# Graph attention in float32: a unit's weighing in three runs of 3, 3 and 2 key tiles, the output projection alone in the fourth place

**Profiler page.** The page is one execution under the profiler, slowest core; times in us unless marked ns, Lnnn a source line. Parts: engine busy times, 40 slices in busy tenths (PEclk is TensorE's granted clock), DMA queues, the critical chain, the costliest instruction groups (busy, mean ns, idle before and its releaser), DMA issues.

```text
span 3819.0 us, 85989 instructions
## 1 busy us (share of the span) xinstructions
PE 3774.8 (99%) x33280; PEld 2578.2 (68%) x33280; DVE 2538.1 (66%) x5124; ACT 2166.6 (57%) x3607; POOL 1313.2 (34%) x1158
## 2 busy tenths in 40 slices
PE   7999999999999999999999999999999999999998
PEld 6888888888876666666666666666666666666665
DVE  5344433443438777777777777777777777777775
ACT  3232232222317766667666676666766767667674
POOL 0000000000005445444454444544445444454443
PEclk9999999999999999999999999999999999999999
DMA  6544545445455555555555555555555555555552
GB/s 237 194 184 162 199 179 183 184 170 192 187 171 155 152 149 160 148 155 156 148 160 148 155 156 148 161 147 155 155 149 160 147 156 155 149 159 148 155 155 87
DMA packets 295023, 617.84 MB, mean 162 GB/s; under 512 B 29201, under 2 KB 61969, under 8 KB 294673
## 3 DMA queue, kind: packets, MB, share of 16 engines
q1 hardware_dynamic: 294672, 613.01, 53.2%
HBM read 411.57 MB, written 201.33 MB: 160 GB/s over the span
## 4 chain that ended last, share of the span: by engine, by line
PE 70%; DVE 0%; DMA 0%; issue 0%; ACT 0%; DVEq 0%; SPq 0%
PE o_ps L765 25%; PE s_ps L736 19%; PE t_ps L750 15%; PE y_ps L777 10%; DMA k_hl<-qk_scratch 0%; DVE probs L672 0%; DVE pT L683 0%; DVE xy L696 0%; ACT probs L630 0%; DVE oT_lo L690 0%; ACT oT_hi L645 0%; DVE low L672 0%; DVE recip L678 0%; DVEq L60 0%; SPq L60 0%
## 5 line engine op out<-in xcount | busy, mean ns | idle before, releaser
L604 POOL TENSOR_SCALAR probs<-probs,recip 128x1024 f32<-128x1024 f32 x1024 | 1154.6, 1128 | 2473.0 <-DVE recip L678 2473.0
L672 DVE CUSTOM_DVE_ANT_0 probs<-s_ps,mask 128x1024 f32<-128x1024 f32 x1024 | 1245.9, 1217 | 60.2 <-PE s_ps L736 60.1
L630 ACT ACTIVATE probs<-probs,low 128x1024 f32<-128x1024 f32 x1024 | 1182.6, 1155 | 2.0 <-DVE low L672 1.9
L636 ACT COPY pT<-t_ps 128x512 f32<-128x512 f32 x1024 | 602.2, 588 | 779.6 <-PE t_ps L750 769.6
L683 DVE COPY pT<-t_ps 128x512 f32<-128x512 f32 x1024 | 697.8, 681 | 513.1 <-PE t_ps L750 494.4
L765 PE MATMUL o_ps<-pT,v_sb 128*64 128x512 f32 x4096 | 992.8, 606 | 0.9 <-DVE pT L683 0.9
L750 PEld LDWEIGHTS t_ps<-ident,probs 64*128 64x128 f32 x16384 | 631.7, 138 | 489.1 <-issue 419.2
L750 PE MATMUL t_ps<-ident,probs 64*128 64x64 f32 x16384 | 701.4, 225 | 5.8 <-DVE pT L683 4.5
L736 PE MATMUL s_ps<-k_hl,q_hh 64*128 64x512 f32 x4096 | 684.7, 412 | 6.1 <-PEq L94 4.2
L765 PEld LDWEIGHTS o_ps<-pT,v_sb 128*64 128x64 f32 x4096 | 249.5, 136 | 365.6 <-issue 339.6
L363 DVE SCALAR_TENSOR_TENSOR lo_out<-qk_ps,bqk,hi_out 128x1024 fp32r<-128x1024 f32 x128 | 164.3, 1284 | 434.7 <-ACT hi_out L274 434.7
(11 more groups left out here) (60 smaller groups left out, 3867.3 us busy)
## 6 DMA issues: line engine op xcount, KB each, us to landing
k_hl<-qk_scratch SPq DMA_DIRECT2D x512, 256.0 KB, 4.5
qk_scratch<-hi_out SPq DMA_DIRECT2D x128, 512.0 KB, 2.6
qk_scratch<-lo_out SPq DMA_DIRECT2D x128, 512.0 KB, 2.6
q_hh<-qk_scratch SPq DMA_DIRECT2D x256, 256.0 KB, 4.0
q_ll<-qk_scratch SPq DMA_DIRECT2D x256, 256.0 KB, 4.2
v_sb<-v_scratch SPq DMA_DIRECT2D x128, 512.0 KB, 4.2
v_scratch<-v_out SPq DMA_DIRECT2D x64, 512.0 KB, 2.9
xy<-in_x SPq DMA_DIRECT2D x128, 256.0 KB, 2.6
```

The costliest lines, as they stand in the source:

```text
L604: nc.gpsimd.tensor_scalar(probs[:, j, :], probs[:, j, :], recip[:, j:j + 1], 1.0, ALU.mult, ALU.mult).then_inc(normed, 1)
L630: nc.scalar.activation(probs[:, j, :], probs[:, j, :], ACT.Exp, bias=low[:, j:j + 1], scale=-1.0, accum_out=total[:, j:j + 1]).then_inc(ex ...
L636: nc.scalar.copy(pT[:, slot, hd, :, (2 * qt + 1) * HD:(2 * qt + 2) * HD], t_ps[1][:, :].rearrange("p (t n) -> p t n", t=T)).then_inc(kept[ ...
L672: nc.vector.tensor_tensor_reduce(probs[:, j, :], s_ps[k % 2][:, :], mask[:, qt, :], 1.0, 3.0e38, ALU.add, ALU.min, low[:, j:j + 1]).then_i ...
```

**Timings so far.**

- median of 3 runs: 3818.89 us
- profiled execution, its own time: 3820.75 us
- profiled execution, span: 3819.0 us
- TensorE matmuls busy (PE): 3774.8 us, 99%
- TensorE weight loads busy (PEld): 2578.2 us, 68%
- VectorE busy (DVE): 2538.1 us, 66%
- ScalarE busy (ACT): 2166.6 us, 57%
- GpSimd busy (POOL): 1313.2 us, 34%
- weighing matmuls (o_ps, L765): 992.8 us busy, 4096 instructions
- output projection (y_ps, L777), first two of its three groups: 214.0 and 200.7 us busy, 512 instructions each
- granted TensorE clock, mean of the span: 0.998

**Computes.**

```python
h = relu(layernorm(x))                               # x: 16 x 1024 x 512
q, k, v = (h @ W + b).reshape(b, n, H, HD)           # for Wq, Wk, Wv; H = 8, HD = 64
scores = einsum('bqhd,bkhd->bhqk', q, k) / sqrt(HD)
scores = scores + (1 - adj) * -1e9                   # adj: 1024 x 1024
attn = softmax(scores)
out = einsum('bhqk,bkhd->bqhd', attn, v).reshape(b, n, d)
return x + out @ Wo + bo
```

**Change tried.** The weighing of a unit is given three places rather than four, the projections move two steps ahead, and the places of the store of y and the load of the next x follow.

```diff
-    V_AT, Y_AT, X_AT = 3, 6, 7
-    OUT_STEP = 4
+    V_AT, Y_AT, X_AT = 3, 4, 5
+    OUT_STEP = 2
     US = 2 * PAIRS
     BT = UT * US
-    OUT_AT = {52: (0, 0), 60: (0, 1), 4: (1, 2), 12: (1, 3), 20: (1, 4), 28: (1, 5), 36: (1, 6), 44: (1, 7)}
-    WEIGH_AT = {4: (0, 1), 6: (2, 3), 8: (4, 5), 10: (6, 7)}
+    OUT_AT = {50: (0, 0), 58: (0, 1), 2: (1, 2), 10: (1, 3), 18: (1, 4), 26: (1, 5), 34: (1, 6), 42: (1, 7)}
+    WEIGH_AT = {4: (0, 1, 2), 6: (3, 4, 5), 8: (6, 7)}
     TAKE_BACK, TAKE_AT = divmod(max(WEIGH_AT) + 1 + UT, UT)
```

**Predicted.** TensorE was taken to set the pace, busy 3774.8 of 3819.0 us. Saving 19 us from one weighing run less per unit and 4 us from the projection's seam gave 3819 - 23 = 3796 us, range 3787 to 3806.

**After the run.** About level: a run takes 0.37% less time than it did.

The changed kernel takes 3804.39 us (median of 6 runs, 3803.59 to 3808.23), the kernel before 3819.05 us (median of 6 runs): a ratio of 0.9963, 95% interval 0.9951 to 0.9976, or 14.7 us less. The profiled executions are 3819.0 and 3802.6 us long, 16.4 us apart; that of the kernel before was 1.7 us slower than its median.

A forecast was written before the change was run, and what follows sets the result against it.

The forecast's parts named there:

- one weighing run less per unit: TensorE's attention sequence: three weighing runs instead of four save 0.15 us in each of 128 units, 19 us.
- the projection's new place: Rival named after the measurement: the gain comes from the output projection standing two steps earlier; 3804 us with four runs.
- the evenness of the four places: Rival named after the measurement: the gain comes from four more even pairs of steps, not fewer runs; no chance given.
- The 4 us that I gave the projection's seam: TensorE behind the output projection: 0.09 us seam, perhaps smaller when transposes follow; 0 to 12 us more saved, counted as 4.
- I expect no new waits: VectorE has about 4 us of work per pair of steps; the shortest pair stays about 4.45 us, so no waits added.
- The strongest way to the other side: Three-tile run starves VectorE, which delays the short pair behind: 0.3 us per unit, 3838 us; slower by over 0.2%: 0.04.

**Why the prediction was right, and which terms were not.**

The forecast was 3796 us, with 3787 to 3806 as its range; 3804.39 us was measured, 14.7 us faster where 23 had been forecast. Nearly all of it comes from two terms: 19 us saved, which was in the sum, and 5 us lost in the first batch, which was not; 14 us together.

**The main cause: one weighing run less per unit, 0.15 us each.** This step was right. A seam is the time that TensorE loses where one kind of matmul follows another. The prediction read the seam of a weighing run as its 1.87 us less four matmul pairs at 0.43 us, 0.15 us, and forecast 128 x 0.15 = 19 us. The units became 20.60 us long instead of 20.75: the three runs of a unit take 7.32 us, where the four took 7.48. Over 121 units, from the first projection of the first batch to one shortly before the end, the two traces differ by 17.7 us. That it is the run and not the projection's new place is shown: with the projection moved and four runs kept, and with the addition of y left at its step, the kernel took 3818.7 us, as before (ratio 0.9997, 0.9987 to 1.0006). That it is not the evenness of the four places is shown too: with the places as changed and one run split in two, it took 3842.04 us, 38 us more than the change: 0.30 us per unit, of which 0.16 is the seam of the run split off, and the rest seams that it makes beside itself.

Why a run costs 0.15 us to leave is shown only as far as the loads go: behind scores, which use the array in tiles of 64 x 128 as the transposes do, the transposes' weights are loaded early; behind a weighing, in tiles of 128 x 64, the loads idle for 0.81 us and begin as the transposes do; behind the projection, in 128 x 128, the seam is 0.09 us. The Trainium skill, "TensorEngine Tiling (Array Packing)", section Tiling Modes, says that changing the tiling mode, and not just the tile, drains TensorE. The rows agree: a gap of 0.15 and of 0.09 us at these two changes of form, none between scores and transposes (0.23 us from start to start, as between two pairs of scores). No run here varied the form alone.

**The 4 us that I gave the projection's seam did not come.** They were to fall away if transposes followed the projection instead of a weighing. The seam is the same with either, 0.32 us from the start of the projection's last matmul to the next kind, 0.09 of it lost, so this term is zero.

**"I expect no new waits" failed, for the first batch.** I took it that the shortest pair of steps stays 4.45 us long, because a weighing or a projection stands in each. That holds from step 50 of the first batch on. Ahead of it there is no projection, so the freed place held nothing but transposes and scores: the pair's own work on TensorE is about 2.6 us, VectorE needed 3.10 us from its first copy to its last (1176.69 to 1179.79), and TensorE waited 1.33 us in each of four units. A unit lasted 19.07 us instead of four pairs of 4.45, 17.8 us, so 5 us were given back. Filling the place, by weighing these four units in four runs again, took the four waits away and gave 3799.17 us. This is the main miss: a term of 5 us that was not in the sum. With it, and without the 4 us of the projection's seam, the sum would have been 3819 - 19 + 5 = 3805 us. Both misses fall to the same side, and the time came out 1.6 us inside the upper end of the range: the range was wide enough for them, but no reason given for it names the 5 us. That part is luck.

**The strongest way to the other side was named for the wrong pair.** I feared a VectorE that runs dry behind a run of three tiles and holds up the short pair. No such wait is in the steady part: its units are all 20.60 or 20.61 us long. What VectorE does hold up is a pair of steps with an empty place. If every unit had one, the change would have been a loss: with three runs and the projections left where they were, the kernel took 3976.64 us, 22.02 us per unit.

The ledger of the two profiled executions, 16.4 us apart where the medians are 14.7: 121 units at 0.147 us, 17.7 us; four units with an empty place, -5.0; and 0.9 us at the start of the attention (transposes at 1161.75 us before, 1160.88 after), which lies ahead of any weighing, where the granted clock was 0.51 from 1155 to 1160 us before and 1.00 after. The remainder, 2.8 us, comes from where the units are cut. The projection stands a pair of steps earlier in the changed kernel, so 2.7 us (the pair's 4.45 less two tiles' weighing, 1.72) are missing ahead of the first projection and come back behind the last. There the last unit's weighing, 7.10 us instead of 8.80, and about 1 us elsewhere make up for them. The 0.9 and the 1.7 us go with the clock of these two executions; that the change brought them is not shown, and the last section speaks against it.

**What to carry to other kernels.**

On an engine that is never idle, count the runs: a change from one kind of matmul to another can have a price that a busy share does not show (here 0.09 to 0.16 us, and none between scores and transposes), and it is read as the difference between the length of a run and its matmuls at their steady spacing. Merging runs pays that price back, 0.15 us at a time, but the place that becomes free must be filled, in the first and last rounds too, where the work that fills it elsewhere does not exist yet. When work moves by a step, look at what its follower on the next engine now meets: the addition of y one step earlier beside another operation turned a move that is free into a loss of 16 us.

**What the runs showed of the hardware that was not expected.**

A wait can be missing in the view of the waits. With four runs per unit and only the projection moved, TensorE's transposes began 0.13 us late in each unit, behind VectorE's copy, about 16 us per execution, and the view lists no such wait. The end of the weighing before them is modelled, and without a wait, too, the next transposes start ahead of it: 1.87 us after the run's start, where the modelled end is at 1.94. The wait was found from the starts alone.

The last unit's weighing, 32 matmuls in one run, took 7.10 us in some traces and 8.80 in others, and neither the number of runs per unit nor the idle time ahead of it decides which. From the chains that ended last, first two kernels with three runs per unit, which have the same two waits ahead of it (1.43 and 0.87 us): the changed kernel, and the one with the projections left where they were.

```profile
3776.25 7.10 PE o_ps L765 x32
```

```profile
3946.82 8.80 PE o_ps L765 x32
```

Then two kernels with four runs, which have the same idle time of 1.22 us two transposes ahead of it: the one with only the projection moved, and the one with the addition of y apart as well.

```profile
3801.34 1.22 issue
...
3805.70 7.10 PE o_ps L765 x32
```

```profile
3784.79 1.22 issue
3786.01 0.69 PE t_ps L750 x15
...
3789.16 8.80 PE o_ps L765 x32
```

Where it took 7.10 us the granted clock stayed at 1.00. Where it took 8.80 the granted clock was 0.63 and 0.61 in the first 4.5 us of the second fence, 0.65 and 0.59 in those of the fourth, and 0.65 and 0.57 in the kernel before: the lower of its two levels (1.2 and 2.4 GHz) for most of that time. In each pair TensorE's waits ahead of the run are the same, and why the clock fell in one and not in the other stays open. The 1.7 us that lie between the profiled executions of the kernel before and of the changed kernel at this place are therefore not a gain that can be put down to the change.
